# First couple of looked-up fields done one field at a time, first table in two halves, one-hot ring of eight

**Trace summary.** One profiled execution on the slowest core, in us unless ns is written; L12 is line 12 of the kernel. 1 busy time (PEld: TensorE's weight loads), 2 busy tenths in 40 slices (PEclk: granted clock), 3 DMA queues, 4 the chain that ended last, 5 costly groups with the idle time before them and its releaser, 6 DMA issues.

```text
span 146.7 us, 3405 instructions
## 1 busy us (share of the span) xinstructions
PE 101.9 (69%) x1532; PEld 85.7 (58%) x1532; DVE 56.9 (39%) x113; ACT 34.6 (24%) x59; POOL 68.6 (47%) x72
## 2 busy tenths in 40 slices
PE   7969999999999962111100010298989999998694
PEld 7948887877878851100000000096977998896492
DVE  0399999999999110000000000005306213410620
ACT  4054470645323131000000000013213332252111
POOL 4777788787887777777777773000000000000000
PEclk9999999999999999555555555559999999999999
DMA  4899965698941211111111111000000000000000
GB/s 92 296 404 365 384 241 179 227 356 277 325 139 40 58 54 54 54 54 54 54 54 54 50 48 45 0 4 4 0 4 4 4 4 4 0 0 4 4 4 3
DMA packets 6001, 14.68 MB, mean 100 GB/s; under 512 B 1889, under 2 KB 2913, under 8 KB 5858
## 3 DMA queue, kind: packets, MB, share of 16 engines
q1 hardware_dynamic: 3938, 10.26, 19.9%
q0 software_dynamic: 2048, 4.20, 9.5%
HBM read 14.45 MB, written 0.00 MB: 99 GB/s over the span
## 4 chain that ended last, share of the span: by engine, by line
PE 38%; DVE 30%; issue 26%; DMA 3%; ACT 1%; SPq 0%; DVEq 0%
DVE onehot L470 16%; PE gram_ps L310 10%; DVE low L460 9%; PE look_ps L341 8%; PE look_ps L275 6%; PE look_ps L351 5%; PE turn_ps L296 4%; DMA ids_wide<-ids_look_dram 3%; DVE dots L478 3%; PE look_ps L321 2%; DVE pairs L492 2%; PE look_ps L333 1%; PE look_ps L360 1%; ACT vecs L554 0%; ACT vecs L565 0%
## 5 line engine op out<-in xcount | busy, mean ns | idle before, releaser
L254 POOL DMA_INDIRECT rows<-tbl_dram,ids_rows x64 | 67.7, 1058 | 20.3 <-issue 19.2
L310 PE MATMUL gram_ps<-vecs 128*27 128x27 f32 x1024 | 15.6, 197 | 37.9 <-issue 35.9
L310 PEld LDWEIGHTS gram_ps<-vecs 128*27 128x27 f32 x1024 | 12.4, 111 | 41.4 <-issue 38.7
L275 PE MATMUL look_ps<-onehot,high 128*128 128x512 f32 x88 | 33.7, 401 | 1.4 <-issue 1.1
L275 PE MATMUL look_ps<-onehot,low 128*128 128x512 f32 x88 | 32.9, 392 | 0.1
L470 DVE TENSOR_SCALAR onehot<-ids_wide,row_ids 128x1024 fp32r<-128x1024 int32 x44 | 30.1, 744 | 5.1 <-DMA ids_wide<-ids_look_dram 5.1
L478 DVE STREAM_TRANSPOSE dots<-gram_ps 128x352 f32<-128x352 f32 (+2 forms) x12 | 5.6, 466 | 58.9 <-PE gram_ps L310 58.9
L565 ACT COPY vecs<-turn_ps 128x512 f32<-128x512 f32 x16 | 9.4, 595 | 56.3 <-PE turn_ps L296 54.0
L275 PEld LDWEIGHTS look_ps<-onehot,high 128*128 128x128 f32 x88 | 16.3, 188 | 6.0 <-issue 1.9
L275 PEld LDWEIGHTS look_ps<-onehot,low 128*128 128x128 f32 x88 | 16.5, 188 | 3.8 <-DVE low L460 0.5
L545 ACT CAST high<-table 128x1024 fp32r<-128x1024 f32 (+1 forms) x10 | 11.3, 1139 | 11.9 <-DMA table<-tbl_dram 10.5
(11 more groups left out here) (34 smaller groups left out, 45.1 us busy)
## 6 DMA issues: line engine op xcount, KB each, us to landing
table<-tbl_dram SPq DMA_DIRECT2D x6, 512.0 KB
ids_wide<-ids_look_dram SPq DMA_DIRECT2D x5, 512.0 KB, 4.5
table<-tbl_dram SPq DMA_DIRECT2D x4, 640.0 KB
rows<-tbl_dram,ids_rows POOLq DMA_INDIRECT x64
w_sb<-w_dram SPq DMA_DIRECT2D x1, 1024.0 KB
w_sb<-w_dram SPq DMA_DIRECT2D x1, 512.0 KB
x_rows<-x_dram SPq DMA_DIRECT2D x1, 256.0 KB
ids_rows<-ids_gather_dram SPq DMA_DIRECT2D x1, 32.0 KB, 1.8
```

The costliest lines, as they stand in the source:

```text
L254: nc.gpsimd.indirect_dma_start(rows[:, t * NG + i, :], None, tables[GATHER_FIELDS[i]], bass.IndirectOffsetOnAxis(ap=ids_rows[:, t * NG + i ...
L275: mm = nc.tensor.matmul(look_ps[:, j % 2 * 2 + f, :], weights, onehot[:, (STEP0[j] + k) % RING, f * BATCH:(f + 1) * BATCH], start=(name == ...
L310: mm = nc.tensor.matmul(gram_ps[32 * j:32 * j + SLOTS, b, q * SLOTS:(q + 1) * SLOTS], v, v, start=True, stop=True)
```

**Old kernel.**

| | before |
|---|---|
| median of 3 runs | 148.44 us (147.92 to 148.75) |
| profiled execution, its own time | 148.63 us |
| its span in the profile | 146.7 us |
| TensorE matmul, busy | 101.9 us (69%) |
| VectorE, busy | 56.9 us (39%) |
| ScalarE, busy | 34.6 us (24%) |
| GpSimd, busy | 68.6 us (47%) |
| mean granted TensorE clock | 0.86 of full speed |

**Computes.**

```python
e = jnp.stack([tbl_0[ids[:, 0]], ..., tbl_25[ids[:, 25]]], axis=1)      # 512 x 26 x 128
combined = jnp.concatenate([e, r_dense_x[:, None, :]], axis=1)          # 512 x 27 x 128
z = jnp.einsum('bfd,bgd->bfg', combined, combined)[:, _TRIU_I, _TRIU_J] # 351 pairs
h = jnp.concatenate([z, r_dense_x], axis=1)
h = jnp.maximum(h @ W_top1 + b_top1, 0.0)                               # 479 -> 512
h = jnp.maximum(h @ W_top2 + b_top2, 0.0)                               # 512 -> 256
y = h @ W_top3                                                          # 256 -> 1
```

**Change tried.** Field 0 of the first couple is now looked up in full before field 1. The row numbers of the two fields come in a transfer each of 256 KB instead of one of 512 KB. Table 0 comes in two transfers, its first four chunks and its last four, and its high and low parts are made in two halves with semaphores of their own. VectorE makes the one-hots of the couple per field, 512 wide instead of 1024. TensorE has a function of its own for the couple. The ring has eight steps, so the first couple fills it, and every later one-hot waits for a step of it to be used. In the later couples TensorE's first step is no longer ordered apart.

```diff
--- before.py
+++ after.py
@@ -36,11 +36,13 @@
 COUPLES = NL // 2
 STEPS = [CHUNKS[2 * j] for j in range(COUPLES)]
 STEP0 = [sum(STEPS[:j]) for j in range(COUPLES + 1)]
-RING = 7
+RING = 8
 WIDE_HELD = 2
-HEAD_STEPS = 4
+
+HEAD = 4
 CODE_SHIFT = 9
 assert all(CHUNKS[2 * j] == CHUNKS[2 * j + 1] for j in range(COUPLES))
+assert STEPS[0] <= RING
 
 
 
@@ -152,6 +154,8 @@
 
         ids_landed = sem("ids_landed")
         wide_landed = [sem(f"wide_landed{j}") for j in range(COUPLES)]
+        wide_first_landed = sem("wide_first_landed")
+        table_first_landed = sem("table_first_landed")
         table_landed = [sem(f"table_landed{i}") for i in range(NL)]
         x_landed, w1_landed, w2_landed, small_landed = sem("x_landed"), sem("w1_landed"), sem("w2_landed"), sem("small_landed")
         rows_landed = [[sem(f"rows_landed{t}_{g}") for g in range(NGROUPS)] for t in range(TILES)]
@@ -161,6 +165,9 @@
         high_ready = sem("high_ready")
         low_ready = sem("low_ready")
         hot_ready = sem("hot_ready")
+        hot_first = sem("hot_first")
+        high_first = sem("high_first")
+        low_first = sem("low_first")
         step_used = sem("step_used")
         look_saved = sem("look_saved")
         last_look_saved = sem("last_look_saved")
@@ -194,6 +201,12 @@
         def tile_vecs(t, slots):
             return vecs[:, t * P // 2:(t + 1) * P // 2, slots, :]
 
+        def head_part(arena):
+            return arena[:, PLACE[0]:PLACE[0] + HEAD, :]
+
+        def rest_part(arena):
+            return arena[:, PLACE[0] + HEAD:PLACE[0] + CHUNKS[0], :]
+
         block = ctx.enter_context(nc.Block())
 
         @block.sync
@@ -213,8 +226,14 @@
                              ).then_inc(table_landed[i], 16)
 
             sp.dma_start(ids_rows[:], ids_gather).then_inc(ids_landed, 16)
-            wide_dma(0)
-            table_dma(0)
+            first_table = looks[0].rearrange("(p k) d -> p k d", p=P)
+            first_ids = ids_look[0:2 * BATCH].rearrange("(f n) -> f n", f=2)
+            sp.dma_start(ids_wide[:, 0, 0:BATCH], first_ids[0:1].to_broadcast([P, BATCH])
+                         ).then_inc(wide_first_landed, 16)
+            sp.dma_start(head_part(table), first_table[:, 0:HEAD]).then_inc(table_first_landed, 16)
+            sp.dma_start(rest_part(table), first_table[:, HEAD:]).then_inc(table_landed[0], 16)
+            sp.dma_start(ids_wide[:, 0, BATCH:], first_ids[1:2].to_broadcast([P, BATCH])
+                         ).then_inc(wide_landed[0], 16)
             table_dma(1)
             wide_dma(1)
             table_dma(2)
@@ -258,27 +277,42 @@
 
         @block.tensor
         def _(pe):
+            def first_look_up(f):
+
+                head = HEAD if f == 0 else 1
+                order = [(name, k) for name in ("high", "low") for k in range(head)]
+                order += [(name, k) for k in range(head, STEPS[0]) for name in ("high", "low")]
+                for name, k in order:
+                    if name == "high":
+                        pe.wait_ge(hot_first if f == 0 else hot_ready, k + 1)
+                    if f == 0 and k == 0:
+                        pe.wait_ge(high_first if name == "high" else low_first, 1)
+                    if k == head or f == 1 and k == 0:
+                        pe.wait_ge(high_ready if name == "high" else low_ready, f + 1)
+                    weights = part(high if name == "high" else low, f)[:, k, :]
+                    mm = nc.tensor.matmul(look_ps[:, f, :], weights, onehot[:, k, f * BATCH:(f + 1) * BATCH],
+                                          start=(name == "high" and k == 0),
+                                          stop=(name == "low" and k == STEPS[0] - 1))
+                    if f == 1 and name == "low":
+                        mm.then_inc(step_used, 1)
+
             def look_up(j):
 
                 if j >= 2:
                     pe.wait_ge(look_saved, j - 1)
-                head = HEAD_STEPS if j == 0 else 1
-                order = [(f, name, k) for name in ("high", "low") for f in range(2) for k in range(head)]
-                order += [(f, name, k) for k in range(head, STEPS[j]) for f in range(2) for name in ("high", "low")]
-                for f, name, k in order:
-                    i = 2 * j + f
-                    if f == 0 and name == "high":
-                        pe.wait_ge(hot_ready, STEP0[j] + k + 1)
-                    if k == 0:
-                        pe.wait_ge(high_ready if name == "high" else low_ready, i + 1)
-                    weights = part(high if name == "high" else low, i)[:, k, :]
-                    mm = nc.tensor.matmul(look_ps[:, j % 2 * 2 + f, :], weights,
-                                          onehot[:, (STEP0[j] + k) % RING, f * BATCH:(f + 1) * BATCH],
-                                          start=(name == "high" and k == 0),
-                                          stop=(name == "low" and k == STEPS[j] - 1))
-                    if f == 1 and name == "low":
-                        mm.then_inc(step_used, 1)
-                    if j == COUPLES - 1 and f == 1 and name == "low" and k % 2 == 1 and k < 2 * NGROUPS:
+                for k in range(STEPS[j]):
+                    pe.wait_ge(hot_ready, STEP0[j] + k + 1)
+                    for f, name in [(0, "high"), (0, "low"), (1, "high"), (1, "low")]:
+                        i = 2 * j + f
+                        if k == 0:
+                            pe.wait_ge(high_ready if name == "high" else low_ready, i + 1)
+                        weights = part(high if name == "high" else low, i)[:, k, :]
+                        mm = nc.tensor.matmul(look_ps[:, j % 2 * 2 + f, :], weights,
+                                              onehot[:, (STEP0[j] + k) % RING, f * BATCH:(f + 1) * BATCH],
+                                              start=(name == "high" and k == 0),
+                                              stop=(name == "low" and k == STEPS[j] - 1))
+                    mm.then_inc(step_used, 1)
+                    if j == COUPLES - 1 and k % 2 == 1 and k < 2 * NGROUPS:
                         turn(0, k // 2)
 
             def turn_x():
@@ -375,7 +409,8 @@
 
             for _ in range(CODE_SHIFT):
                 nc.tensor.matmul(gram_ps[:, 0, 0:4 * SLOTS], zeros[:], zeros[:, 0:4 * SLOTS], start=True, stop=True)
-            look_up(0)
+            first_look_up(0)
+            first_look_up(1)
             pe.wait_ge(consts_ready, len(CHUNK_KINDS) + 1)
             turn_x()
             for j in range(1, COUPLES):
@@ -455,18 +490,25 @@
         def _(dve):
             copy = nc.vector.tensor_copy
 
+            def subtract(out, a, b):
+                return nc.vector.tensor_tensor(out, a, b.bitcast(F32), ALU.subtract)
+
             def make_low(i):
                 dve.wait_ge(high_ready, i + 1)
-                nc.vector.tensor_tensor(part(low, i), part(table, i), part(high, i).bitcast(F32), ALU.subtract
-                                        ).then_inc(low_ready, 1)
+                subtract(part(low, i), part(table, i), part(high, i)).then_inc(low_ready, 1)
+
+            def make_first_hot(f, k0, k1):
+                for k in range(k0, k1):
+                    cols = slice(f * BATCH, (f + 1) * BATCH)
+                    nc.vector.tensor_scalar(onehot[:, k, cols], ids_wide[:, 0, cols], row_ids[:, kind(0), k:k + 1],
+                                            None, ALU.is_equal).then_inc(hot_first if f == 0 else hot_ready, 1)
 
             def make_hot(j, k):
                 if k == 0:
                     dve.wait_ge(wide_landed[j], 16)
                 q = STEP0[j] + k
-                if q >= RING:
-
-                    dve.wait_ge(step_used, q - RING + 1)
+
+                dve.wait_ge(step_used, q - RING + 1)
                 nc.vector.tensor_scalar(onehot[:, q % RING, :], ids_wide[:, j % WIDE_HELD, :],
                                         row_ids[:, kind(j), k:k + 1], None, ALU.is_equal).then_inc(hot_ready, 1)
 
@@ -513,12 +555,17 @@
             nc.vector.memset(zeros[:], 0.0).then_inc(zeros_ready, 1)
             nc.vector.memset(pairs[:, PAIRS:], 0.0)
             dve.wait_ge(consts_ready, len(CHUNK_KINDS))
-            for k in range(HEAD_STEPS):
-                make_hot(0, k)
-            make_low(0)
+            dve.wait_ge(wide_first_landed, 16)
+            make_first_hot(0, 0, HEAD)
+            dve.wait_ge(high_first, 1)
+            subtract(head_part(low), head_part(table), head_part(high)).then_inc(low_first, 1)
+            make_first_hot(0, HEAD, STEPS[0])
+            dve.wait_ge(high_ready, 1)
+            subtract(rest_part(low), rest_part(table), rest_part(high)).then_inc(low_ready, 1)
+            dve.wait_ge(wide_landed[0], 16)
+            make_first_hot(1, 0, HEAD)
             make_low(1)
-            for k in range(HEAD_STEPS, STEPS[0]):
-                make_hot(0, k)
+            make_first_hot(1, HEAD, STEPS[0])
             for j in range(1, COUPLES):
```

(5 more changed lines are left out.)

**Estimate beforehand.** VectorE was taken to set the pace up to 43.05 us: 1.2 us saved less 0.6 us added gives 0.6 us. Equal weight on 147.8 us (gain reaches the end) and 148.4 us gave 147.9 us, range 144.5 to 150.5 us.

**Outcome.** New time over old: 1.021, so slower.

| | before | after |
|---|---|---|
| median | 148.59 us (10 runs) | 151.52 us (10 runs) |
| ratio, with its 95% interval | | 1.021 (1.016 to 1.0265) |
| profiled execution, its own time | 148.63 us | 151.21 us |
| its span | 146.7 us | 149.4 us |
| VectorE, busy | 56.9 us | 58.0 us |

The change made the kernel 2.9 us slower. The first view is the chain of waits of the kernel after, in order of time (start us, us, what).

What follows compares the result with a forecast made beforehand.

Steps and rivals of the forecast that it cites:

- VectorE sets the pace where the change acts: Head of the kernel: the chain of waits stays on VectorE's one-hots and low parts from 6.12 us to 43.05 us.
- about half of a gain there to the end: From 43.05 us to the end: 147.8 us if the 0.6 us arrive, 148.4 us if not, about equal weight; taken 147.9 us.
- the first half of the row numbers comes 1.2 us earlier: Row-number transfer at the start: the first 256 KB arrive 1.2 us earlier, estimated from 4.82 us for 512 KB.
- the narrow one-hots add 0.5 us to VectorE: First couple on VectorE: sixteen 512-wide one-hots replace eight of 744 ns, with some 30 ns fixed cost each, adding about 0.5 us.
- the gain: At the hand-over to TensorE, 43.05 us: 1.2 us saved less 0.6 us added, so 0.6 us earlier.
- a fixed amount of work: TensorE's first products, 55 to 95.60 us: if so, the 0.6 us reach the end, 147.8 us; about equal weight.
- ends with the gathers: End of TensorE's first products: if it hangs on the gathers, no gain reaches the end, 148.4 us; about equal weight.
- the change leaves the gathers alone: GpSimd's gathers, the last started at 88.79 us: taken as unaffected by the change, so the time would stay 148.4 us.
- Its strongest way to a slower kernel: TensorE's program: some twelve more waits shift later code, crawl three instructions longer, about 151 us; slower overall had chance 0.25.

**Why the prediction was wrong.**

The main cause of the outcome: the kernel's end follows GpSimd's 64 gathers, and the sixteen 512-wide one-hots on VectorE delay those gathers. After the change four early gathers took 7.13 us instead of 4.48 us, the last one started at 91.13 us instead of 88.79 us, the first products reached full rate at 98.38 us instead of 95.60 us, and the kernel took 151.52 us instead of 148.59 us. With only the one-hots of the first couple halved in the kernel before, and nothing else, the last gather started 3.04 us later and the kernel took 152.39 us (ratio 1.0165, 1.004 to 1.029). With the new transfers alone it took 148.79 us, with the split low part alone 148.81 us: no change in either. No run took the narrow one-hots out of the changed kernel, and none tried the new order of VectorE's work alone, so their share in the 2.9 us is argued from these runs.

Point by point:

- The prediction said that VectorE sets the pace where the change acts, up to 43.05 us, and took about half of a gain there to the end. The chain of waits was read rightly, but the stretch does not set the end. When VectorE began 2.13 us later than before (smaller transfers alone), the kernel took the same time; when the look-ups ended some 10 us later (products held back until the gathers were in), it did too.
- It estimated that the first half of the row numbers comes 1.2 us earlier. VectorE started at 5.30 us instead of 6.12 us, 0.82 us earlier. Right in kind, a third too large.
- It estimated that the narrow one-hots add 0.5 us to VectorE, with a fixed cost of some 30 ns for each that no row showed. Four of them take 1.58 us in the chain, so sixteen some 6.4 us, where the eight wide ones took 2.77 and 2.61 us, 5.4 us in all: 1.0 us more, twice the estimate. At the hand-over to TensorE 0.07 us were left of the gain instead of 0.6 us. This had no effect on the time.
- It left open whether the crawl of TensorE's first products (from 55 us to 95.60 us before) is a fixed amount of work or ends with the gathers, and gave the two about equal weight. The second is true. With the last 8 gathers taken from GpSimd its last gather started 10.24 us earlier, the crawl ended 11.27 us earlier and the kernel took 137.13 us.
- For that case it said that the change leaves the gathers alone. This is the step that failed and that turned the sign: the gathers were put at no cost without a reason, and their last one came 2.34 us later. The prediction followed what the change does to VectorE's own time and never asked what the new instructions do to GpSimd, though the trace before holds the hint: gathers of 1.50 us at 9.35 us and 1.76 us at 29.89 us, while VectorE makes low parts, against 0.95 us at 4.19 us, when VectorE is idle.
- Its strongest way to a slower kernel, 151 us, was that more waits shift TensorE's code and lengthen the crawl. The number was near by luck; the reason was not borne out. TensorE's code is the same in the kernel with narrow one-hots alone as in the kernel before, and the crawl there ended at 98.89 us against 95.60 us. In the changed kernel the gathers account for 2.34 us of the crawl's 2.78 us; the other 0.44 us lie within what the distance from the last gather to the crawl's end varies in the six runs with all 64 gathers (6.7 to 7.3 us).
- The range of 144.5 to 150.5 us allowed for slower only through that reason, and missed.

Two patterns of the traces tell more on how VectorE delays GpSimd. First, in the kernel before, all nine gathers that began while VectorE subtracted ended 0.81 to 0.83 us after the end of that subtraction. Second, beside one-hots the gathers keep step with them. From the kernel before, VectorE and GpSimd:

```profile
17.14 4.72 DVE L470 TENSOR_SCALAR onehot<-ids_wide,row_ids 128x1024 fp32r<-128x1024 int32 x7
18.34 1.02 POOL L254 DMA_INDIRECT rows<-tbl_dram,ids_rows  x1 [0.30 <-issue]
19.67 1.02 POOL L254 DMA_INDIRECT rows<-tbl_dram,ids_rows  x1 [0.30 <-issue]
20.99 1.02 POOL L254 DMA_INDIRECT rows<-tbl_dram,ids_rows  x1 [0.30 <-issue]
```

A wide one-hot comes every 0.66 us here and a gather every 1.32 to 1.33 us, two one-hots. With the narrow one-hots alone, one comes every 0.40 us and the gathers of 8.32 and 12.97 us are each followed by the next 1.59 us later, four one-hots. With VectorE idle a gather comes every 1.25 us. So it looks as if a gather can go on only where an instruction of VectorE ends: 1.25 us is rounded up to two wide or to four narrow ones. This is argued from the traces and was not tested.

The Trainium skill, page "SBUF — State Buffer", section "Who interferes with whom", says that VectorE and GpSimd share a pair of ports, that a VectorE instruction which takes it holds it whole, and that `tensor_scalar` can be such an instruction. The longer gathers beside the narrow `tensor_scalar` one-hots (1.24 and 1.28 us at 6.78 and 8.32 us with the one-hots halved alone, against 1.02 us beside the wide ones before) and their keeping step agree with it in kind.

Left open: why the gather of 2.67 us in the changed kernel lasted until the end of four narrow one-hots, 1.71 us after the subtraction that it met, as two did in the changed kernel with the transfers of before, where the other gathers ended 0.8 to 0.9 us after theirs. No run varied the width of the one-hots further or the pause between them. Also open is what makes TensorE crawl while the gathers run; the runs show when it ends, not why it is there.

**What to carry to other kernels.**

Before reckoning a gain at the head of a kernel, find what its end follows. A long stretch of "issue" with no releaser may be tied to another engine's work without a wait in the program, and one run that holds the stretch back with a real wait, or takes some of the suspected work away, shows it. When an engine issues gathers back to back, every delay of one moves the last, so cutting VectorE's instructions into narrower ones beside it can cost more than the earlier start brings. Count such a chain (here 64 gathers, one in 1.25 us with VectorE idle) as a candidate for the critical path even where the chain of waits does not name it.

**What the runs showed of the hardware.**

- A gather of 128 rows occupies GpSimd for 0.94 us while VectorE is idle and mostly for 1.02 us while VectorE makes 1024-wide one-hots in a row. Beside 512-wide one-hots it took 1.18 to 1.29 us.
- A gather that began during a subtraction of VectorE ended 0.81 to 0.83 us after it in the kernel before (1.25 to 1.76 us long). Where a subtraction and narrow one-hots followed each other, gathers took up to 2.76 us.
- After some 25 to 30 products at full rate, TensorE's first products crawl while the gathers run, before the change from 56 us on: one matmul or weight load in 0.7 us until about 72 us, in 1.4 us until about 91 us, then in 0.7 us again. The granted clock fell to 0.50 of full speed, the lower of the two levels (1.2 of 2.4 GHz), between 58 and 59 us, after TensorE had been nearly idle since 55.4 us. It stayed there through both paces, so it does not explain the change between them. The look-ups before 54 us ran at full rate beside the same gathers.
- In six runs with all 64 gathers (the kernels before and after, the kernel after with the first transfers of before, and the kernel before with the smaller transfers, the narrow one-hots or the split low part) full rate came back 6.7 to 7.3 us after the start of the last gather. With 56 gathers it was 5.8 us.
- A program that lets TensorE crawl for 40 us and one that lets it wait for 27.61 us instead take the same time, within 0.8%.
